# Position bias and image mask added by TensorE; head masks, mixing identity, scatter residual and keys' bias of the second block moved off VectorE

### Which function is being tuned?

```python
# h: tokens of one image (36 patches + class token = 37), width 192
h = concat(cls_tok, patches @ W + b + pos_embed)
n = layernorm(h)
# first attention: 8 heads of 96
logits = (n @ w_q) @ (n @ w_k).T * 96 ** -0.5 + pos_bias[key - query]   # one row of sums per head
h = h + softmax(logits) @ (n @ w_v) @ w_o
# second block, on layernorm(h): 12 heads of 16
normed = ln(layernorm(h)) * g1 + b1
scores = sigmoid(normed @ Wr + br)
routed = the 6 tokens of the image with the lowest scores               # ties: lower index first
attn_out = softmax(q @ k.T / 4) @ v @ Wo + bo                           # q = normed @ Wq + bq, ...
pooled = sum(scores / (sum(scores) + 1e-6) * normed)
mix_out = (normed + scores * pooled) @ Wm + bm
h2 = layernorm(h) + where(routed, attn_out, mix_out)
out = h + h2 + gelu((ln(h2) * g2 + b2) @ W1 + bf1) @ W2 + bf2         # width 768
```

### Which lines change?

The scores now begin with one matmul that adds the position bias (in two rounded halves, hi and lo, stacked on 128 partitions), and the image mask comes from three more rows of the queries' and keys' operand. The scale is split between queries and keys. In the second block the values are laid out with gaps of zeros, so that each head has its own matmul of 18 or 12 columns into its own rows; identity matmuls add the mixed values and the residual; ScalarE takes the keys' bias, the spread matrix and a copy of the sum; GpSimd takes the mask of unrouted tokens and clears the values' buffers.

```diff
-RELP, TOKP, WIN = 80, 48, 80
+RELP, TOKP, WIN = 80, 48, 64
+            sp.dma_start(qk_all[D1:D1 + IMAGES[0]], a["apart"]).then_inc(ld_apart, 16)
...
-                pool.tensor_tensor(bias[:, :, at], bias_rep[:], cst("apart", GT)[:, at]..., ALU.add)   # three times
+            def clear_v2(b):
+                pool.wait_ge(probs_ready, 3 * (b + 1))
+                pool.memset(v2[b], 0.0).then_inc(v2_zeroed, 1)
...
-                act.copy(bias_rep[:].rearrange("p h k -> p (h k)"), bank(REP_BANK, GT, 0, H1 * TOK))
+            def round_windows(q):
+                act.wait_ge(windows_read, 16)
+                act.copy(windows_hl[0:WIN, heads(q)]..., windows_of(q)).then_inc(windows_hi_ready, 1)
...
             def exponent(q, g):
-                    act.activation(exp1[0:n, u, i * n:(i + 1) * n], logits[0:n, u, i * n:(i + 1) * n], ACT.Exp,
+                    act.activation(exp1[0:n, u, i * n:(i + 1) * n], bank(SCORE_BANK[u], n, i * n, n), ACT.Exp,
...
             def softmax_max(q, g):
-                dve.wait_ge(bias_ready, IMAGES[0])
-                dve.scalar_tensor_tensor(out=lg, in0=bank(SCORE_BANK[u], ...), scalar=float(D1) ** -0.5, in1=bias[0:n, heads(q), 0:n], ...)
-                dve.tensor_reduce(negmax[0:n, u], lg, AX_X, ALU.max, negate=True)
+                dve.tensor_reduce(negmax[0:n, u], bank(SCORE_BANK[u], ...), AX_X, ALU.max, negate=True)
+            def split_windows(q):
+                dve.tensor_tensor(windows_hl[WIN:, heads(q)]..., windows_of(q), windows_hl[0:WIN, heads(q)]..., ALU.subtract)
...
             def scores(q, g):
+                if g == 0:
+                    pe.wait_ge(windows_lo_ready, q + 1)
+                pe.matmul(out..., flip[:, 0:n], windows_hl[:, heads(q), 0:n], start=True, stop=False)
                 for i in range(QUAD):
-                    mm = pe.matmul(bank(...), qk[:, hd, 0, cols(g)], qk[:, hd, 1, cols(g)], start=True, stop=True)
+                    mm = pe.matmul(bank(...), qk[:, hd, 0, cols(g)], qk[:, hd, 1, cols(g)], start=False, stop=(i == QUAD - 1))
...
             def probs_values2(g):
                 for k in range(2):
-                    mm = pe.matmul(y_bank(g, EH, k * s, s), vm2[0:n, g, half(k)], probs2_t[0:n, g, k * s:(k + 1) * s], start=True, stop=True)
+                    for h in range(HC):
+                        hd = k * HC + h
+                        at = hd * EH - h * D2
+                        mm = pe.matmul(y_bank(g, EH, k * s1, s1), v2[g % 2][0:n, at:at + EH], probs2_t[0:n, g, hd * s1:(hd + 1) * s1],
+                                       start=(h == 0), stop=(h == HC - 1))
...
             def mix(g):
+                pe.matmul(bank(VM_BANK, n, 0, E), ident[0:n, 0:n], m2[0:n, g], start=True, stop=False)
-                pe.matmul(bank(VM_BANK, n, 0, E), spread[:, g, 0:n], vm2[:, g, E:], start=True, stop=True)
+                pe.matmul(bank(VM_BANK, n, 0, E), spread[:, g, 0:n], m2[:, g], start=False, stop=True)
...
             def scatter(g):
+                pe.wait_ge(mixed_ready, g + 1)
+                pe.matmul(y_bank(g, n, SCAT_AT, E), ident[0:n, 0:n], mixed[0:n, g], start=True, stop=False)
                 pe.wait_ge(attn2_copied, g + 1)
-                pe.matmul(y_bank(g, n, SCAT_AT, E), sel_t[:, g, 0:n], attn2[:, g], start=True, stop=True)
+                pe.matmul(y_bank(g, n, SCAT_AT, E), sel_t[:, g, 0:n], attn2[:, g], start=False, stop=True)
...
-            def own_ctx2(g):      # VectorE: multiply by the head mask, then sum over heads
+            def copy_ctx2(g):
+                dve.tensor_copy(ctx2_t[0:EH, g, :, 0:s], y_bank(g, EH, 0, 2 * s)...)
-            def residual2(g):     # VectorE: scatter's result + mixed, then the moments
+            def moments3(g):
+                dve.bn_stats(stats3[0:n, g], y_bank(g, n, SCAT_AT, E))
+            def copy_h3(g):       # ScalarE
+                act.copy(h3[0:n, g], y_bank(g, n, SCAT_AT, E)).then_inc(h3_copied, 1)
-            def bias_k2(g):       # VectorE, both halves in one
+            def bias_k2(g):       # ScalarE, one activation for each half
+                    act.activation(k2_t[0:EH, g, k, 0:n], y_bank(g, EH, k * n, n), ACT.Identity, bias=bk[:, k:k + 1])
-                dve.scalar_tensor_tensor(out=spread[0:n, g, 0:n], in0=mine[0:n, g, 0:n], scalar=share[0:n, g:g + 1], in1=ident[0:n, 0:n], ...)
+                act.activation(spread[0:n, g, 0:n], mine[0:n, g, 0:n], ACT.Copy, scale=share[0:n, g:g + 1])
-                dve.tensor_tensor(vm2[0:n, g], bank(VM_BANK, n, 0, 2 * E), bv_none[0:n], ALU.add)
+                dve.tensor_tensor(v2[g % 2][0:n]..., bank(VM_BANK, n, 0, E)..., bv[0:n]..., ALU.add)
+                act.copy(m2[0:n, g], bank(VM_BANK, n, E, E))
```

More of the change, by code:

```diff
@@ L54 @@
 CONST, _at = {}, 0
-for _name, _n in (("ident", 128), ("flip", GT), ("apart", GT), ("same", GT), ("lower", GT), ("slot", GS), ("headq", HC), ("head", HC)):
+for _name, _n in (("ident", 128), ("flip", GT), ("same", GT), ("lower", GT), ("slot", GS), ("headq", HC)):
     CONST[_name] = (_at, _at + _n)
@@ L86, in vit_block @@
         rows = sb("rows", [MIXP, len(ROWNAMES), E])
-        g1, b1, w_r, _, _, g2, b2, b_ff2 = (rows[0:GT, n] for n in range(len(ROWNAMES)))
-        bv_none = rows[0:GT, 3:5].rearrange("p a e -> p (a e)")
+        g1, b1, w_r, bv, g2, b2, b_ff2 = (rows[0:GT, n] for n in range(len(ROWNAMES)))
         warm = sb("warm", [128, 128])
@@ L99, in vit_block @@
         windows = sb("windows", [WIN, H1 * TOK])
-        bias_rep = sb("bias_rep", [GT, H1, TOK])
-        bias = sb("bias", [GT, H1, GT])
+        windows_hl, flip = sb("windows_hl", [2 * WIN, H1, GT], F32R), sb("flip", [2 * WIN, GT], F32R)
         w_v0, w_v1 = sb("w_v0", [E0, QUADS, QV]), sb("w_v1", [E1, QUADS, QV])
@@ L161, in spent @@
             return flat.rearrange("p (g n) -> p g n", g=shape[0])
-        qk2, vm2 = spent(GT, G, 2 * E), sb("vm2", [MIXP, G, 2 * E])
+        qk2, m2 = spent(GT, G, 2 * E), sb("m2", [MIXP, G, E])
+        v2 = [exp1[:].rearrange("p u n -> p (u n)")[:, b * 3 * QUAD * GT:b * 3 * QUAD * GT + H2 * EH] for b in range(2)]
         k2_t = sb("k2_t", [EH + 3, G, 2, GT])
-        q2 = sb("q2", [EH, G, 2, GS])
         q2_heads = sb("q2_heads", [EH + 3, G, 2, HS[0]])
@@ L229, in vit_block @@
         qk_done, qk_copied_act, qk_copied_dve = sem("qk_done"), sem("qk_copied_act"), sem("qk_copied_dve")
-        score_done, logits_ready, negmax_ready, exp1_ready, den1_inv_ready, probs_ready = (
-            sem(n) for n in ("score_done", "logits_ready", "negmax_ready", "exp1_ready", "den1_inv_ready", "probs_ready"))
+        score_done, negmax_ready, exp1_ready, den1_inv_ready, probs_ready = (
+            sem(n) for n in ("score_done", "negmax_ready", "exp1_ready", "den1_inv_ready", "probs_ready"))
         probs_turned, pt_copied, pv_done, ctx1_copied, wo_done = (
@@ L256, in vit_block @@
             sem(n) for n in ("h2b_ready", "h3b_ready", "ff1_done", "gelu_done", "ff2_done", "y_ready"))
+        v2_zeroed, v2_ready, m2_ready, h3_summed, h3_copied = (sem(n) for n in ("v2_zeroed", "v2_ready", "m2_ready", "h3_summed", "h3_copied"))
         PADS = 5
@@ L266, in heads, with windows_of @@
             return slice(q * QUAD, (q + 1) * QUAD)
+        def windows_of(q):
+            at = slice(q * QUAD * TOK, (q + 1) * QUAD * TOK)
+            return windows[:, at].rearrange("p (h k) -> p h k", h=QUAD).unsqueeze(2).broadcast_to([WIN, QUAD, IMAGES[0], TOK])
         def unit(q, g):
@@ L375, in split_w_qk @@
                 pool.tensor_tensor(w_qk_lo[:, q], w_qk0[:, q], w_qk_hi[:, q].bitcast(F32), ALU.subtract).then_inc(qk_lo_ready, 1)
[L377 to L383, removed]
             def softmax_norm(q, g):
@@ L424, in normed, with keep_mask @@
                 pool.tensor_scalar(n2[0:n, g], h2[0:n, g], rstd2[0:n, g, 0:1], shift2[0:n, g:g + 1], ALU.mult, ALU.add).then_inc(n2_ready, 1)
+            def keep_mask(g):
+                n = ROWS[g]
+                pool.wait_ge(less_done, g + 1)
+                pool.wait_ge(tied_done, g + 1)
+                pool.tensor_scalar(unrouted[0:n, g:g + 1], n_less[0:n, g:g + 1], n_tied[0:n, g:g + 1], float(SEL),
+                                   ALU.add, ALU.is_ge).then_inc(unrouted_ready, 1)
             def softmax_2(g):
@@ L476, in _ @@
             split_w_f_lo()
+            clear_v2(0)
             ln2(0)
             softmax_norm(1, 2)
+            clear_v2(1)
             ln2(1)
@@ L482, in _ @@
             normed(1)
+            keep_mask(0)
             ln2(2)
+            keep_mask(1)
             softmax_2(0)
@@ L488, in _ @@
             ln3(0)
+            keep_mask(2)
             softmax_2(2)
@@ L576, in copy_qk2, with copy_m2, lay_spread @@
                 act.copy(qk2[0:n, g], y_bank(g, n, 0, 2 * E)).then_inc(qk2_copied, 1)
+            def copy_m2(g):
+                n = ROWS[g]
+                act.wait_ge(vm2_done, g + 1)
+                act.wait_ge(v2_ready, g + 1)
+                if g == 0:
```

(107 more changed lines are left out.)

118 lines of the change are left out of this document (54 added, 64 removed).

### What does the profiler show before the change?

How to read it: one execution, slowest core, us unless ns; L and a number is a source line. 1 busy time by engine, 2 the same in 40 slices (tenths; PEclk the granted TensorE clock), 3 DMA queues, 4 the chain that set the end, 5 groups by cost and what they waited for, 6 DMA issues and landing times.

```text
span 101.7 us, 1659 instructions; the slowest of 8 cores (98.3 to 101.7 us)
## 1 busy us (share of the span) xinstructions
PE 83.7 (82%) x539; PEld 73.8 (73%) x539; DVE 61.6 (61%) x183; ACT 40.6 (40%) x130; POOL 38.8 (38%) x63
## 2 busy tenths in 40 slices
PE   5955994699699958689997899599984589999980
PEld 5843983588598947588895888399862459999960
DVE  0002279933896795799878997895987970612110
ACT  0500056129544494976522230173424165533220
POOL 7300152306904908773953910202602981600000
PEclk9999999759999999999999999966999855799998
DMA  2989999202999990000000000000000000001100
GB/s 30 309 176 263 247 230 221 65 0 35 261 220 264 249 251 20 0 3 6 0 0 0 0 0 6 0 0 0 3 0 3 0 0 6 0 0 34 34 0 22
DMA packets 4284, 7.53 MB, mean 74 GB/s; under 512 B 1090, under 2 KB 2590, under 8 KB 4276
## 3 DMA queue, kind: packets, MB, share of 16 engines
q1 hardware_dynamic: 3748, 6.68, 27.3%
q10 hardware_dynamic: 528, 0.75, 3.1%
HBM read 7.20 MB, written 0.23 MB: 73 GB/s over the span
## 4 chain that ended last, share of the span: by engine, by line
PE 42%; DVE 23%; DMA 10%; POOL 8%; issue 7%; ACT 4%; SPq 2%; DVEq 0%; POOLq 0%
DMA w_v<-in_w_v 10%; PE pair L1341 6%; PE pair L1184 4%; POOL w_qk_lo L375 4%; PE pair L1172 3%; DVE w_v_hl L726 3%; DVE logits L764 2%; POOL bias L382 2%; DVE negmax L767 2%; DVE probs_t L779 2%; PE pair L1297 2%; DVE n L923 2%; PE pair L1323 2%; PE pair L1324 2%; PE pair L1282 2%
## 5 line engine op out<-in xcount | busy, mean ns | idle before, releaser
L554 ACT ACTIVATE logits<-logits,negmax 111x111 f32<-111x111 f32 (+1 forms) x24 | 8.7, 368 | 2.7 <-DVE negmax L767 2.7
L1060 PE MATMUL pair<-w_tok,x_t 128*111 128x192 f32 (+1 forms) x36 | 7.2, 349 | 2.6 <-DMA x_t<-in_x_t 2.5
L1184 PE MATMUL pair<-w_o,ctx_t 96*111 96x192 f32 (+1 forms) x48 | 8.7, 328 | 0.1
L1060 PEld LDWEIGHTS pair<-w_tok,x_t 128*111 128x111 f32 (+1 forms) x36 | 5.9, 179 | 3.7 <-DMA x_t<-in_x_t 2.0
L1184 PEld LDWEIGHTS pair<-w_o,ctx_t 96*111 96x111 f32 (+1 forms) x48 | 7.3, 165 | 0.6 <-ACT ctx_t L560 0.4
L390 POOL TENSOR_TENSOR probs<-logits,den_inv 111x444 f32<-111x444 f32 (+1 forms) x6 | 5.1, 844 | 6.8 <-DVE den_inv L772 6.8
L616 ACT ACTIVATE x_t<-pair,vecs 128x222 f32<-128x222 f32 (+1 forms) x12 | 4.6, 385 | 6.7 <-PE pair L1326 6.4
L705 DVE BATCH_NORM_STATS2 stats<-pair 111x6 f32<-111x192 f32 (+1 forms) x3 | 1.1, 361 | 9.6 <-PE pair L1064 9.6
L1341 PE MATMUL pair<-w_ff,x_t 128*111 128x192 f32 (+1 forms) x36 | 6.8, 331 | 0.0
L1172 PE MATMUL pair<-probs_t,v 111*96 111x111 f32 (+1 forms) x48 | 5.6, 258 | 1.3 <-DVE probs_t L779 1.3
L1172 PEld LDWEIGHTS pair<-probs_t,v 111*96 111x96 f32 (+1 forms) x48 | 4.9, 163 | 2.2 <-issue 1.2
(11 more groups left out here) (186 smaller groups left out, 263.6 us busy)
## 6 DMA issues: line engine op xcount, KB each, us to landing
w_qk<-in_w_qk SPq DMA_DIRECT2D x2, 384.0 KB, 8.8
w_tok<-in_w_tok ACTq DMA_DIRECT2D x2, 288.0 KB, 4.6
w_o<-in_w_o SPq DMA_DIRECT2D x1, 576.0 KB, 5.1
w_ff<-in_w_ff SPq DMA_DIRECT2D x1, 576.0 KB, 8.3
rows<-in_rows SPq DMA_DIRECT2D x1, 420.0 KB, 8.3
w_v<-in_w_v SPq DMA_DIRECT2D x2, 192.0 KB, 7.9
w_qk<-in_w_qk SPq DMA_DIRECT2D x2, 192.0 KB, 10.6
w_qk<-in_w_b SPq DMA_DIRECT2D x1, 384.0 KB, 4.8
```

What stands on the lines that cost most here:

```text
L554: act.activation(exp1[0:n, u, i * n:(i + 1) * n], logits[0:n, u, i * n:(i + 1) * n], ACT.Exp, bias=negmax[0:n, u, i:i + 1], accum_out=den1 ...
L1060: pe.matmul(out, x_of(g, c), w_tok[:, c], start=(c == 0), stop=False)
L1184: mm = pe.matmul(bank(WO_BANK, n, 0, E), ctx1_t[:, hd, cols(g)], w_o[:, hd], start=(hd == 0), stop=(hd == H1 - 1))
```

### What were the times without the change?

| what | value |
|---|---|
| three timed runs | 102.85, 102.78, 109.47 us |
| median | 102.85 us |
| profiled execution (its slowest core, 4): span | 101.7 us |
| spans of the eight cores in it | 98.3 to 101.7 us |
| granted TensorE clock, cores 1, 3, 6 | 0.963, 0.960, 0.959 |
| granted TensorE clock, the other five | 0.929 to 0.932 |
| busy in the span: TensorE matmul, its weight load | 83.7 us (82%), 73.8 us (73%) |
| busy in the span: VectorE, ScalarE, GpSimd | 61.6, 40.6, 38.8 us |
| chain that ended last: TensorE, VectorE, DMA, GpSimd, ScalarE | 42%, 23%, 10%, 8%, 4% |

### Did it help?

The kernel now needs 12.6% more time.

| what | before | after |
|---|---|---|
| median of the runs | 103.07 us | 115.21 us |
| lowest and highest | 102.78 to 109.47 us | 115.04 to 116.47 us |
| profiled execution | | 115.17 us, slowest core's span 113.4 us |
| spans of the eight cores | 98.3 to 101.7 us | 107.4 to 113.4 us |
| granted clock of the cores | 0.929 to 0.963 | 0.879 to 0.953 |

The ratio of after to before is 1.126, 95% interval 1.121 to 1.131: the change makes the kernel slower by an eighth. A kernel runs in one of two states, and all ratios are taken from executions in the faster one, so they differ a little from the quotient of the medians (here 1.118).

The account below looks back on a forecast made before the run. VectorE and ScalarE were taken to set the pace around the first attention, TensorE in the second block's middle. First attention -2, second block +3.2, clock -2: sum -0.8, so 102.0 us, range 99.6 to 104.4 us.

Parts of the forecast that it names:

- the clock: TensorE's granted clock: a fuller TensorE should keep more of the 2.4 GHz level, -2 us if it holds.
- The narrow matmuls' own price: Second block, probabilities times values: 24 records take about 2.2 us a group, 1.8 more; +3.6 for two groups, +0.5 third.
- strongest way to slower: Second block: narrow matmuls do not hold the clock up, a group costs 1 us more, 105.5 us; slower by over 2%: 0.26.
- The first attention: First attention: dropping GpSimd's bias additions and VectorE's sums, with PSUM read directly, gains 2 us of TensorE's 2.6 us idle.
- VectorE's residual sum, head masks and lighter load: Second block: residual sum and head masks leave the chain, -1.2 us; VectorE's lighter load from 53 to 66 us, -0.4.
- the mixing: Second block: the two identity matmuls of the mixing add 0.7 us.
- the scatter: Second block: the identity matmuls of the scatter fill waits.

### Why was the prediction wrong?

The forecast was 102.0 us, no change beyond 2%; the kernel took 115.2 us, 12.6% more than before.

**Main cause.** The product of probabilities and values in the second block went from two matmuls a group of images to twelve, each with its own load of weights, on the engine that was already full there. With only this product put back to two wide matmuls the kernel took 1.035 of the time before, not 1.126; with only the twelve narrow ones put into the old kernel it took 1.096. So 9 to 10 of the 12.6 per cent are theirs. They split in two. With as many matmuls but 108 columns each instead of 18 the kernel took 1.086. So 4.0% (1.126 less 1.086) goes away with nothing but the columns changed, and it came by TensorE's lower clock: at full clock a batch of 108 columns is no shorter than one of 18 (2.27 against 2.04 us), but from 60 to 97 us the cores spent 8.5 us (their middle) at 1.2 GHz with 108 columns, as in the kernel before, and 17 us with 18. The 8.5 us between them cost 4.3 us at most, half of them (an estimate); 4.0% is 4.1 us. The other 5.1% (1.086 less 1.035) is the price of their number, with the little more of the lower clock that this run had than the one with two wide matmuls (8.5 against 7 us). Three batches at full clock, 2.04 us each less the 1.3 us of the old product, make 4.8 us.

**The step that failed first: the clock.** The prediction said that a fuller TensorE would keep the full clock, worth -2 us. TensorE did get fuller, busy 10.00 of 10 us from 74 to 84 us, and was granted 0.64 of full speed there, and 0.54 from 90 to 96 us, where it was busy 6.00 of 6. The kernel before had shown it already: the clock was 0.79 where TensorE was busy 7.95 of 8 us, and 0.65 where it was busy 5.00 of 5. Ahead of the fall at 76.8 us it had run the first batch of narrow matmuls and some of the wide ones behind it, with no wait. In the slowest core of the run with 108 columns a matmul TensorE was less busy from 74 to 84 us, 8.95 of 10, and kept the clock at 1.00. The busy share of the profile therefore did not tell what the clock would be. Another part of the lower clock is not theirs: in the slowest core it lasted 7 us between 66 and 74 us, ahead of the first of them, while six of the eight cores had hardly any there. Why stays open. The Trainium skill, in "TensorE: Matmul & The Clock Gate", section "What's actually happening", says that the default state is throttled and that activity releases it, by how busy the engine has been. If busy is read as the busy share in the profile, these rows go against it, and the measurement decides.

**The narrow matmuls' own price** was right at full clock and too small in all. The prediction had 2.2 us a group for the 24 records of the twelve matmuls; the first batch took 2.04 us, 0.085 a record. It had the three groups add 4.1 us; in the slowest core they added 7.6 (8.9 less 1.3), because the other two batches ran wholly or mostly at 1.2 GHz (3.75 and 3.11 us), and the third, which was to fall half into idle time, shortened TensorE's wait ahead of it by 0.4 us only (2.0 to 1.6). Its strongest way to slower was loads at the 1.2 GHz level, with a group 1 us dearer and no gain by the clock, 105.5 us. These terms do not make that sum, but 107 us (102.85 - 2 + 3.2 + 3). A batch wholly at the lower clock cost 1.7 us more than one at full clock (3.75 less 2.04), and left out was that the rest of the stage would run at the lower clock for longer as well. By the Trainium skill, "TensorE: Matmul & The Clock Gate", section "LDWEIGHTS (loading the stationary operand)", a load takes as many nanoseconds as it has columns divided by 1.2: an estimate of 80 ns for 96 columns. The trace agrees at full clock, 85 ns a record; at the lower clock it shows 156.

**The first attention: -2 us predicted, nothing measured.** With this part alone the kernel took 0.998 (0.993 to 1.004). The prediction took TensorE's idle time, 2.6 us of 10, as the most that could be had, and most of it as had. VectorE's sums did go and the first maximum came 0.9 us earlier. But from the first maximum to the first residual sum the core then took 16.4 us instead of 15.4. TensorE's list holds the last projection and two more units' scores ahead of the first unit's transposes, and the third unit's scores began 13.2 us after the first projection matmul in both kernels: they wait for the copies of the last projection, which came no earlier, so the earlier maximum had nothing to hand on. Behind that point the bias matmuls come on top, 0.2 to 0.3 us each from start to start; TensorE was busy 8.07 of 10 us instead of 7.38, and 8.00 of 8 instead of 7.78 in the 8 us that followed. That the list and these copies are what gave it back is read from the timelines; no run changed them.

**VectorE's residual sum, head masks and lighter load: -1.6 us predicted, nothing seen of it.** With the wide product back, which brings the head masks back and leaves the moves to ScalarE and the identity matmuls in, the kernel was still 3.5% slower than before. With the identity matmuls and their ScalarE steps out as well it was 2.0% slower, so somewhat under half of that seems to be theirs, some 1.5 us where the prediction had 0.7 for the mixing and none for the scatter; the intervals of the two runs all but touch. Of the rest, which carries ScalarE's copy of the mixing columns, the keys' bias, GpSimd's mask and clearing of buffers, the trace with the wide product back shows one mechanism: ScalarE does its steps in a fixed order, and the copy of the attention's output, for which TensorE waited 1.3 us, stood behind a copy that itself waited 1.76 us for VectorE. How the 2.0% divides was not tried, nor whether it is all there in the changed kernel itself, where that wait of TensorE's is 0.5 us or none. With the wide product back, a wait of 1.0 us for another ScalarE step went away when that step was moved up, and the time went from 1.035 to 1.032 only, within the intervals.

### What carries over to other kernels?

Count matmuls, not columns, when a product is cut by head: behind a load of 96 columns a matmul of 18 columns cost TensorE about as much as one of 108 (0.085 against 0.095 us a record). The mask and sum on VectorE that the cut saved, about 0.9 us a group less 0.2 for the copy in their place, were paid with 1.6 us of TensorE (2.04 less 0.4) at full clock and 3.4 (3.75 less 0.37) at half. A stretch in which TensorE is busy all the time can still be granted the lower clock; look at the granted clock behind the work that is added, not at the busy share. And what is taken off an engine on the chain gains only what the list of the next engine lets through: trace the first result that comes earlier down to the end of its stage, core by core, before giving it a price.

### What did the runs show of the hardware?

- A matmul record with a load of 96 columns starts every 0.085 us at full clock and every 0.156 us at 1.2 GHz when it streams 18 columns, and every 0.095 us at full clock when it streams 108 (2.27 us / 24).
- In the slowest core of the changed kernel the clock was at 1.2 GHz from 77 to 87 us, and in each of these ten slices of 1 us TensorE's records leave no gap. The stretches of the lower clock differ between the cores of one execution: in the changed kernel three of eight had it in the second batch, all of them in most of the third.
- The 24 exponentials of the first attention (16 of 111 columns, 8 of 74) took 339 ns in the mean reading PSUM, against 368 ns reading SBUF. With the first attention's part alone, the time was no shorter for it.
- Cores of one execution do the same step up to 3 us apart (the first projection matmul at 23.1 to 25.9 us before), so a lead of under a microsecond read from two traces of different cores says nothing.
